# A new order of loads and instructions in an eight-core modulated-convolution and expert kernel

### What does this kernel compute?

```python
def _layer(x, style, w, b, mw, mb, typ):
    s = style @ mw.T + mb
    weight = SCALE * w * s[:, None, :, None]
    demod = lax.rsqrt(jnp.sum(weight * weight, axis=(2, 3)) + EPS)
    weight = weight * demod[:, :, None, None]
    ...
out = x                                   # x is (64, 64, 1024), 8 samples on each core
for i, typ in enumerate(('same', 'upsample', 'same', 'downsample')):
    out = _layer(out, style, weights[i], biases[i], mod_w[i], mod_b[i], typ)
...
logits = x_flat @ gate_w.T + expert_bias
one_hot = jax.nn.one_hot(jnp.argmax(logits, axis=-1), E)
base_out = jnp.einsum('bth,oh->bto', x, W_up)
z = jnp.einsum('nh,erh->ner', x_flat, lora_A)
d = jnp.einsum('ner,ehr->neh', z, lora_B) * SCALE
delta = jnp.einsum('neh,ne->nh', d, one_hot)
return x_in + base_out + delta
```

### What does the change do?

SyncE loads x of the first sample right behind the modulation's inputs, and x of the second sample behind the edge inputs; ScalarE's queue loads the table of h instead. The square root reads its input straight from PSUM. The copies of the edge columns of h go from VectorE to ScalarE. The odd taps of R are written for both samples in one instruction instead of two, at twice the size. The biases of u are all made ahead, which leaves out the step `edge_u_outermost`. The middle term of y is written once by ScalarE (256 columns instead of 512) and read twice by VectorE; for this the two halves of Y change places, as do the rows of the weights on the host, and GpSimd writes the two edge columns in two instructions. All four engines get a new order of calls; shown here are the first calls of ScalarE, VectorE and TensorE and the last of TensorE.

```diff
-            sp.dma_start(stat32[:, H_TAB:HS_TAB, :], early_rows["h_tab"].rearrange("p (t c) -> p t c", c=C)).then_inc(l_htab, 16)
-            sp.dma_start(x_cols(0, 1)[:, 1:], early_rows["x_first1"]).then_inc(x0_landed[1], 16)
+            sp.dma_start(x_cols(0, 0)[:, 1:], early_rows["x_first0"]).then_inc(x0_landed[0], 16)
             load_taps(1, 3, l_w3)
             sp.dma_start(stat32[:, Q_TAB:R_TAB, :], early_rows["q_tab"].rearrange("p (t c) -> p t c", c=C)).then_inc(l_qtab, 16)
             load_taps(0, 3, l_w1)
             sp.dma_start(edge_in[:], early_rows["edge_in"]).then_inc(l_ends, 16)
+            sp.dma_start(x_cols(0, 1)[:, 1:], early_rows["x_first1"]).then_inc(x0_landed[1], 16)
             load_x(1)
...
-                nc.gpsimd.tensor_copy(Y[:, a, 0:S:S - 1].unsqueeze(2),
-                                      y_fix[:, 0:2, 2 * i + a:2 * i + a + 1]).then_inc(y_cols, 1)
+                column = 2 * i + a
+                nc.gpsimd.tensor_copy(Y[:, a, N - 1:N], y_fix[:, 1, column:column + 1])
+                nc.gpsimd.tensor_copy(Y[:, a, N:N + 1], y_fix[:, 0, column:column + 1]).then_inc(y_cols, 1)
...
-                act.dma_start(x_cols(0, 0)[:, 1:], early_rows["x_first0"]).then_inc(x0_landed[0], 16)
+                act.dma_start(stat32[:, H_TAB:HS_TAB, :], early_rows["h_tab"].rearrange("p (t c) -> p t c", c=C)).then_inc(l_htab, 16)
...
-                act.wait_ge(var_ready, 1)
-                nc.scalar.activation(rt_tmp[:], var[:], ACT.Sqrt).then_inc(root_ready, 1)
+                act.wait_ge(d_psum, 1)
+                nc.scalar.activation(rt_tmp[:], dP.rearrange("p (i b) -> p i b", b=B), ACT.Sqrt, scale=SCALE * SCALE, bias=eps[:, 0:1]).then_inc(root_ready, 1)
...
+            def edge_h_columns():
+                act.wait_ge(h_raw_ready, 1)
+                act.wait_ge(pool_zeros, 2)
+                nc.scalar.activation(h_col[0:C, 1, :], h_raw[0:C, 9, :], ACT.Copy)
+                nc.scalar.activation(h_col[C:P, 0, :], h_raw[C:P, 0, :], ACT.Copy).then_inc(h_col_ready, 1)
...
-                nc.scalar.activation(mid[:, 0:S].rearrange("p (f m) -> p f m", f=2),
-                                     hB[a][:, 0:N].unsqueeze(1).broadcast_to([P, 2, N]), ACT.Identity,
-                                     scale=d_all[:, 3, 2 * i + a:2 * i + a + 1],
+                nc.scalar.activation(mid[:], hB[a][:, 0:N], ACT.Identity, scale=d_all[:, 3, 2 * i + a:2 * i + a + 1],
                                      bias=y_fix[:, 2, 2 * i + a:2 * i + a + 1]).then_inc(y_mid, 1)
...
             square_weights()
+            h_table_hi()
             h_table0(0)
-            h_table_hi()
-            h_table0(1)
             root()
             t_scale0(0)
             h_from_psum(0, 0)
+            h_table0(1)
             scale_t(1, 0)
+            edge_h_columns()
             q_scale0(0)
+            h_columns(0, 0)
             split_x(1, 0)
+            split_x(1, 1)
+            qr_table_hi()
             h_from_psum(0, 1)
-            h_columns(0, 0)
+            r_from_psum(0, 0)
+            ffn_hi(0, 0)
...
-                nc.vector.tensor_scalar(u_bias8[:], s2[:], conv_b[:, 1:2], 2 * BLUR[0], ALU.mult, ALU.mult).then_inc(bias_ready, 1)
+                nc.vector.tensor_scalar(u_bias[0:C, 1:8, :], over(s2[0:C, :], 7), conv_b[0:C, 1:2], 2.0, ALU.mult, ALU.mult)
+                nc.vector.tensor_scalar(u_bias[C:P, 0:7, :], over(s2[C:P, :], 7), conv_b[C:P, 1:2], 2.0, ALU.mult, ALU.mult)
+                nc.vector.tensor_scalar(u_bias[0:C, 0, :], s2[0:C, :], conv_b[0:C, 1:2], 2 * (1 - BLUR[0]), ALU.mult, ALU.mult)
+                nc.vector.tensor_scalar(u_bias[C:P, 7, :], s2[C:P, :], conv_b[C:P, 1:2], 2 * (1 - BLUR[0]),
+                                        ALU.mult, ALU.mult).then_inc(bias_ready, 1)
...
-            def r_odd_from_psum(i, a):
-
-                if a == 0:
-                    dve.wait_ge(r_psum, i + 1)
+            def r_odd_from_psum(i):
+
+                dve.wait_ge(r_psum, i + 1)
                 if i > 1:
-                    dve.wait_ge(r_lo, split_upto(i - 1, a))
-                if upto(i, a) == 1:
+                    dve.wait_ge(r_lo, split_upto(i - 1, 1))
+                if i == 0:
                     dve.wait_ge(e1_ready, 1)
-                odd, scale = r_odd_taps(a), col(E1, i, a)[C:P, :]
-                nc.vector.tensor_scalar(r_places(i, a, 0, 1)[:, 0:3], odd, scale, None, ALU.mult)
-                nc.vector.tensor_scalar(r_places(i, a, C, 0)[:, 1:4], odd, scale, None, ALU.mult).then_inc(r_odd, 1)
+                odd = qr_both[C:P, :, 0:3 * C].rearrange("p a (t c) -> p a t c", c=C)
+                scale = E1[C:P, 2 * i:2 * i + 2].unsqueeze(2).unsqueeze(3).broadcast_to([C, 2, 3, C])
+                nc.vector.tensor_tensor(r_both(i, 0, 1)[:, :, 0:3], odd, scale, ALU.mult)
+                nc.vector.tensor_tensor(r_both(i, C, 0)[:, :, 1:4], odd, scale, ALU.mult).then_inc(r_odd, 1)
...
-                nc.vector.scalar_tensor_tensor(Y[:, a, 1:S - 1], yB[:, 1:S - 1], d_all[:, 3, 2 * i + a:2 * i + a + 1],
-                                               mid[:, 1:S - 1], ALU.mult, ALU.add).then_inc(y_out, 1)
+                halves = [[N + 1, 2], [1, N - 1]]
+                nc.vector.scalar_tensor_tensor(bass.AP(Y, S * a, [[2 * S, P]] + halves), bass.AP(yB, 0, [[512, P]] + halves),
+                                               d_all[:, 3, 2 * i + a:2 * i + a + 1], bass.AP(mid, 0, [[N, P], [1, 2], [1, N - 1]]),
+                                               ALU.mult, ALU.add).then_inc(y_out, 1)
...
-            def edge_u_outermost():
-
-                dve.wait_ge(ue_biased, 1)
-                nc.vector.tensor_tensor(u_edge[0:C, 1, :], u_edge[0:C, 1, :], u_bias8[0:C, :], ALU.subtract)
-                nc.vector.tensor_tensor(u_edge[C:P, 8, :], u_edge[C:P, 8, :], u_bias8[C:P, :], ALU.subtract).then_inc(ue_ready, 1)
...
+            h_table_sum()
+            sum_weights()
             first_scale()
-            sum_weights()
-            h_table_sum()
+            h_table_lo()
             all_scales()
             square_scales()
-            h_table_lo()
+            later_scales()
+            t_tap_sums()
             variance()
-            later_scales()
             demod_roots()
-            t_tap_sums()
+            t_taps()
+            scale_edge_x()
             scale_e3()
-            t_taps()
+            scale_e1()
             t_scale0(1)
             scale_b0()
+            edge_h()
             scale_e2()
+            r_tap_sums()
+            edge_h_scale()
+            r_taps()
+            q_scale0(1)
             edge_biases()
-            r_tap_sums()
-            scale_edge_x()
-            r_taps()
-            scale_e1()
-            q_scale0(1)
-            edge_h()
+            h_differences(0, 0)
+            edge_h_mix()
+            split_x(1, 0)
+            qr_table_lo()
+            r_odd_from_psum(0)
+            edge_u_scale()
+            edge_u_bias()
+            r_sums(0, 0)
...
             modulations()
+            fill()
+            fill()
             demod()
-            fill()
             conv_h0(0)
+            edge_h()
             make_q0()
-            edge_h()
             conv_h0(1)
             make_r0()
-            fill()
             edge_u()
             conv_h(1, 0)
+            edge_v()
             conv_y0(0)
...
             ffn(3, 0, 0, 6)
+            ffn(3, 1, 0, 6)
+            ffn(3, 0, 6, 12)
+            ffn(3, 1, 6, 12)
+            ffn(3, 1, 12, 18)
             low_rank(2, 2)
-            ffn(3, 0, 6, 12)
             ffn(3, 0, 12, 18)
             ffn(3, 0, 18, 24)
+            ffn(3, 1, 18, 24)
             ffn(3, 2, 0, 6)
+            turn_z(3)
             ffn(3, 2, 6, 12)
-            ffn(3, 1, 0, 6)
-            ffn(3, 1, 6, 12)
+            low_rank(3, 0)
             ffn(3, 2, 12, 18)
-            turn_z(3)
-            ffn(3, 1, 12, 18)
-            low_rank(3, 0)
-            ffn(3, 1, 18, 24)
             low_rank(3, 1)
             ffn(3, 2, 18, 24)
             low_rank(3, 2)
@@ -1485,7 +1484,7 @@
         tabs[row, :, tab, column, :] = w[:, tap, :]
 
     ffn = np.concatenate([gate_w, lora_A.reshape(E * R, T), W_up]).T
...
-    ffn = ffn.reshape(T // (4 * P), P, 2, 2, -1).transpose(1, 2, 0, 3, 4).reshape(P, T // P, -1)
+    ffn = ffn.reshape(T // (4 * P), P, 2, 2, -1)[:, :, ::-1].transpose(1, 2, 0, 3, 4).reshape(P, T // P, -1)
```

More of the change, by code:

```diff
@@ L97, in adaln_ffn_kernel @@
         s_sq = sb("s_sq", [P, L // 2, 2, B])
-        u_bias8, v_bias = sb("u_bias8", [P, B]), sb("v_bias", [P, B])
+        u_bias, v_bias = sb("u_bias", [P, EDGES * 4, B]), sb("v_bias", [P, B])
         h_col = sb("h_col", [P, 2, B])
@@ L102, in adaln_ffn_kernel @@
         warm = sb("warm", [P, 2])
+        eps = sb("eps", [P, 1])
         filler = sb("filler", [P, P])
@@ L132, in adaln_ffn_kernel @@
         RR = sb("RR", [P, 2, 2, 12 * C], F32R)
-        mid = sb("mid", [P, S + 2])
+        mid = sb("mid", [P, N])
```

(282 more changed lines are left out.)

9 lines of the change are left out of this document (2 added, 7 removed).

### Where does the old version spend its time?

How to read it: one execution, slowest core, us unless ns; L and a number is a source line. 1 busy time by engine, 2 the same in 40 slices (tenths; PEclk the granted TensorE clock), 3 DMA queues, 4 the chain that set the end, 5 groups by cost and what they waited for, 6 DMA issues and landing times.

```text
span 111.5 us, 1928 instructions; the slowest of 8 cores (109.3 to 111.5 us)
## 1 busy us (share of the span) xinstructions
PE 104.5 (94%) x691; PEld 100.2 (90%) x691; DVE 84.6 (76%) x207; ACT 57.2 (51%) x103; POOL 6.7 (6%) x30
## 2 busy tenths in 40 slices
PE   6949999989979999999999999999999999999980
PEld 6928989879959999999989999999999999999970
DVE  6479499999999999999989999688966805422041
ACT  5241468969897999565316792684524032000000
POOL 6000000001001000008400000000000000000000
PEclk9995899999999999999999999999999999999999
DMA  3979989986600000400696450000040000040013
GB/s 71 205 194 294 287 252 330 300 291 209 239 3 0 6 0 0 141 0 0 193 303 254 195 188 3 6 0 0 0 188 0 0 6 0 0 188 0 0 52 136
DMA packets 5592, 12.64 MB, mean 113 GB/s; under 512 B 496, under 2 KB 2928, under 8 KB 5584
## 3 DMA queue, kind: packets, MB, share of 16 engines
q1 hardware_dynamic: 5296, 12.08, 33.4%
q10 hardware_dynamic: 288, 0.46, 2.0%
HBM read 10.44 MB, written 2.10 MB: 112 GB/s over the span
## 4 chain that ended last, share of the span: by engine, by line
PE 55%; DVE 26%; DMA 11%; issue 4%; ACT 2%; DVEq 0%
PE f1B L1326 11%; PE f2B L1326 11%; PE f0B L1326 9%; DVE WT L854 7%; DMA X<-early 6%; PE yB L1295 5%; DMA rows<-x 5%; PE h0B L1191 3%; PE qrB L1248 2%; DVE Y L896 2%; PE h1B L1191 2%; PE qrB L1268 2%; PE tB L1310 2%; DVE G L865 2%; DVE RR L890 2%
## 5 line engine op out<-in xcount | busy, mean ns | idle before, releaser
L1326 PE MATMUL f1B<-WT,YT 128*128 128x384 f32 x96 | 19.0, 339 | 0.0
L1326 PE MATMUL f2B<-WT,YT 128*128 128x384 f32 x96 | 18.8, 337 | 0.0
L1326 PEld LDWEIGHTS f2B<-WT,YT 128*128 128x128 f32 x96 | 16.6, 188 | 0.0
L1326 PEld LDWEIGHTS f1B<-WT,YT 128*128 128x128 f32 x96 | 16.5, 188 | 0.1
L1326 PE MATMUL f0B<-WT,YT 128*128 128x292 f32 x96 | 14.5, 299 | 0.2 <-DVE rows L935 0.2
L1326 PEld LDWEIGHTS f0B<-WT,YT 128*128 128x128 f32 x96 | 13.5, 188 | 0.5 <-issue 0.5
L1295 PE MATMUL yB<-G,RR 128*128 128x256 f32 x72 | 9.6, 282 | 0.0
L896 DVE SCALAR_TENSOR_TENSOR Y<-yB,d_all,mid 128x510 f32<-128x510 f32 x8 | 6.0, 746 | 4.1 <-PE yB L1295 3.8
L1295 PEld LDWEIGHTS yB<-G,RR 128*128 128x128 f32 x72 | 9.0, 189 | 0.0
L531 ACT ACTIVATE YT<-tB 128x512 fp32r<-128x512 f32 x8 | 4.8, 598 | 5.8 <-PE tB L1310 5.8
L536 ACT ACTIVATE zT<-tB 96x128 fp32r<-96x128 f32 x4 | 1.1, 268 | 11.5 <-PE tB L1333 11.5
(11 more groups left out here) (186 smaller groups left out, 207.3 us busy)
## 6 DMA issues: line engine op xcount, KB each, us to landing
rows<-x SPq DMA_DIRECT2D x4, 512.0 KB, 7.1
X<-early SPq DMA_DIRECT2D x3, 512.0 KB, 9.0
rows<-ffn_w SPq DMA_DIRECT2D x2, 768.0 KB, 15.4
stage<-ffn_w SPq DMA_DIRECT2D x2, 768.0 KB, 10.9
out<-rows SPq DMA_DIRECT2D x3, 512.0 KB, 2.6
stage<-ffn_w SPq DMA_DIRECT2D x2, 584.0 KB, 11.8
taps<-early SPq DMA_DIRECT2D x3, 128.0 KB, 7.2
stage<-lora_b SPq DMA_DIRECT2D x1, 384.0 KB, 3.2
```

The lines of the kernel that those rows point to most:

```text
L1326: mm = pe.matmul(fB[r][:, 0:n], YT[:, j % 2, w, c, :], WT[:, m, c, n0:n0 + n], start=(k == 0), stop=(k == FP - 1))
```

### What were the times without the change?

| | us |
|---|---|
| time, median of 3 runs | 112.22 (112.14 to 112.27) |
| the profiled execution | 113.33 |
| its span on the slowest core (core 2) | 111.5 |
| spans of the 8 cores | 109.3 to 111.5 |
| TensorE busy with matmuls | 104.5 (94%) |
| VectorE busy | 84.6 (76%) |
| ScalarE busy | 57.2 (51%) |
| GpSimd busy | 6.7 (6%) |

### What was expected?

It took TensorE to hardly rest from about 12 us to the last multiplication, leaving gains mainly at the start; 0.4 + 0.9 + 0.3 - 0.3 = 1.3 us gave 110.9 us, between 109.5 and 112.6 us.

### What happened to the run time?

Change in run time: +4.1%.

The kernel became slower: 117.0 us (median of 4 runs, 116.88 to 117.23) against 112.25 us (112.14 to 112.37), a ratio of 1.041 with a 95% interval of 1.038 to 1.045. Timed once more beside the kernel before, the ratio was 1.033 (1.020 to 1.046). The span of the slowest core went from 111.5 to 114.8 us. All ratios here leave out the executions in which one half of the chip ran slower as a whole or which took over 1.5% more than the fastest, so a ratio need not be the quotient of the medians beside it.

The account below looks back on a forecast made before the run.

Parts of the forecast that it names:

- x would be there by 7 us: At the start: the first x, loaded ahead of the table of h, was expected to be there by 7 us.
- the start near 7.9 us: On TensorE: h of the first sample was expected to start near 7.9 us instead of 8.34 us.
- the 0.4 us gained: At the start: the gain counted for h of the first sample starting earlier, 0.4 us.
- the demodulation comes about 1 us later than 6.62 us: At the start: scales behind the table's sum and low part on VectorE delay the demodulation by about 1 us.
- half of the 1.9 us of clock comes back: TensorE's granted clock: less idling before the first h was to regain 0.9 us of about 1.9 us lost.
- The 0.3 us credited to a lighter VectorE: On VectorE: merged odd taps save some 0.45 us a pair, moved edge work another 0.6 us; 0.3 us counted.
- The 0.3 us for new waits of the new order: New waits from the new order of calls, put at a cost of 0.3 us.
- The rival that the prediction named: At the start: TensorE idles over 1 us, every core's clock falls, late scales delay q's taps: about 113.0 us; slower 0.22.

### Why was the prediction wrong?

The prediction was 110.9 us, faster; the kernel took 117.0 us against 112.25 us. The main cause: the table of h, moved from SyncE's queue to the second place on ScalarE's, was first used by VectorE at 6.34 to 7.44 us instead of 5.33 to 6.22 us; VectorE, which takes its work in the order of its list, had the scales behind that table; so TensorE stood idle for up to 3.4 us before the demodulation, and on five of the eight cores its clock then fell to 1.2 GHz, on the slowest for some 10 us, which by its mean clock took 5.3 us, where the slowest core of the kernel before lost 1.9 us. With only the table and the first x put back on their old queues, and the rest of the change in place, the kernel took 112.2 us, 0.999 of the kernel before. With twelve filler matmuls in the idle stretch and nothing else changed, every core ran at 0.994 or more, and the kernel took 114.0 us, 1.013: of the 4.75 us lost, some 2 to 3 us are the clock, and the rest is the late start itself. With VectorE's scales put ahead of the table and the loads left as changed, it took 114.4 us, 1.016; the kernel before with nothing but the new loads took 114.6 us, 1.019. So the late load costs about half alone, and VectorE's new list makes it the whole.

Point by point:

- That x would be there by 7 us: right. Its load landed at 5.3 to 6.6 us instead of 7.4 to 8.3 us, and the first h no longer waits for x on any core. But the start near 7.9 us and the 0.4 us gained with it did not come: h follows the late demodulation and started at 8.66 to 9.78 us, against 7.44 to 8.34 us in the kernel before.
- That the scales stand behind the table's sum and low part, so that the demodulation comes about 1 us later than 6.62 us: this is the step that failed. It priced the instructions put in front (the list is 1.15 us longer from the table to the demodulation: 1.98 us after, 0.83 us in the kernel before with the new loads), and took the table to land when it did before. It did not ask what the queue change does to the table, which landed at 6.3 to 7.4 us instead of 4.2 to 5.8 us, and so put the wait for it at nothing. The demodulation came at 8.32 to 9.42 us on the eight cores, 1.7 to 2.8 us later than 6.62 us.
- That TensorE idles less often, so that half of the 1.9 us of clock comes back: wrong in sign, and it follows from the step above. The wait before the demodulation grew from 0.68 to 1.19 us on the eight cores to 1.05 to 3.40 us, and the clock loss of the slowest core from 1.9 to 5.3 us. By the mean clocks this term is off by 4.3 us (5.3 us lost where 1.0 us was left in the sum), of a miss of 6.1 us; in the time itself the twelve fillers, which restored the clock, took back 3.0 us.
- The 0.3 us credited to a lighter VectorE: the odd taps were sized about right (two merged instructions of 0.56 us replace four of 0.42 us, which saves 1.68 - 1.12 = 0.56 us a pair where 0.45 us was the estimate). The whole was not: VectorE's busy time on core 6 fell by 1.5 us (84.3 to 82.8 us), where four pairs and the 0.6 us of edge work make 2.4 us. Nothing of it reaches the end. With the table put back, eight cores at full clock spanned 109.2 to 109.9 us; a core of the kernel before at full clock spanned 109.3 us. From 40 to 106 us TensorE was busy for 66.0 of 66 us on core 6 of both, so there an engine beside it that gets lighter has nothing to give.
- The 0.3 us for new waits of the new order: it was right to count some, and they eat the gain. From 12 to 40 us TensorE of core 6 waited 0.81 and 0.27 us for VectorE in the kernel before, and 0.59 and 0.47 us, the second in a new place, with the table put back.
- The rival that the prediction named (one idle stretch, the clock falls, late scales, 113.0 us) was what happened, on five cores rather than on every one, and at more than its price: the low clock lasted on core 7 from before 10 us into the stretch from 16 to 20 us, where on core 2 of the kernel before it was over by 14 us. The prediction had weighed this rival on the demodulation 1 us late and not on the table, and gave 0.22 to slower.

The trace shows the low clock following the idle stretch; the Trainium skill, "TensorE: Matmul & The Clock Gate", Part 1, calls it a gate that passes half the pulses unless recent activity holds it open, and adds that the number of slow matmuls differs from run to run of one kernel. The runs agree with both: the low clock is 0.50 of the full one, and core 2 of the kernel after had mean clocks of 0.996, 0.955, 0.969 and 0.952 in four executions.

On the late table: the transfers of SyncE's queue are under way beside it (the DMA engines of core 7 had a busy share of 0.94 from 6 to 8 us), and the weights of the squares are in front of it on its own queue. On core 7 those were used at 5.63 us and the table at 7.25 us. The weights of the squares became later too, first on their queue in both kernels: used at 4.09 to 5.88 us, against 3.87 to 5.13 us before. With the table on ScalarE's queue and out of the scales' way in VectorE's list, they are what still held the demodulation to 7.6 us and more on three cores. The Trainium skill, "DMA: Bandwidth & Descriptors", Queues, rings and completion order, says that each engine takes turns between the queues that have work, a packet at a time; the landing times fit this, but no run here separated the queue in front from the sharing beside it.

One point stays open: how the 1.3% of the kernel with twelve fillers divides between the late scales themselves and the fillers, which on two cores held the demodulation back by 0.68 and 0.75 us.

### What carries over to other kernels?

When a load changes its queue, ask first who waits for the load that took the worse place, and what stands behind that wait in the list of the engine: here a 128 KB table held up scales that did not need it. An idle stretch of TensorE near the start has to be priced twice, as the wait and as the work behind it at half clock, and a few fillers in it show the two prices apart. Where TensorE is busy with hardly a gap for the rest of the kernel, as here, taking work off the engines beside it showed no gain.

### What did the runs show of the hardware that was not expected?

The length of the idle stretch does not say which core's clock falls. In one execution of the kernel after, core 0 waited 3.03 us before the demodulation and computed the first h in 2.00 us, at full clock, while core 5 waited 1.84 us and needed 3.61 us. Core 0:

```profile
8.91 0.41 PE L1148 MATMUL f0B<-s_sq,w_sum 128*64 128x16 f32 x8 [3.03 <-DVE s_sq L678]
...
9.26 2.00 PE L1190 MATMUL h0B<-X,h_tab 128*128 128x256 f32 x8
```

Core 5:

```profile
8.57 0.41 PE L1148 MATMUL f0B<-s_sq,w_sum 128*64 128x16 f32 x8 [1.84 <-DVE s_sq L678]
...
8.91 3.61 PE L1190 MATMUL h0B<-X,h_tab 128*128 128x256 f32 x8
```

In the kernel before, waits of 0.68 and 0.79 us were enough on core 0, whose first h took 3.50 us. With eight cores, and the time that of the slowest, one core whose clock falls is enough; with the table put back, and waits of 1.56 us at most, all eight kept theirs in the profiled execution. Nor did the loads land alike: the same table, issued at 1.52 us on every core, was used from 6.34 us on core 2 to 7.44 us on core 3.
